# An attention and routed-FFN block: transposed scores one slot earlier, q projected behind them, three row buffers

**Profiler page.** How to read it: one execution, slowest core, us unless ns; L and a number is a source line. 1 busy time by engine, 2 the same in 40 slices (tenths; PEclk the granted TensorE clock), 3 DMA queues, 4 the chain that set the end, 5 groups by cost and what they waited for, 6 DMA issues and landing times.

```text
span 569.7 us, 11638 instructions
## 1 busy us (share of the span) xinstructions
PE 459.9 (81%) x4137; PEld 364.0 (64%) x4137; DVE 431.3 (76%) x987; ACT 293.4 (51%) x425; POOL 213.2 (37%) x233
## 2 busy tenths in 40 slices
PE   5627589889889889899889998898407999999950
PEld 4325467668668667667666777566306988888850
DVE  3657547798898898998888997785622799999960
ACT  1253157456466465465464674356204777677630
POOL 8422022323343343343242353213330044455475
PEclk9957679999999999999999999899656999999995
DMA  8596596596897898898899787723359514470111
GB/s 259 180 120 85 74 133 86 101 151 77 165 143 157 164 136 165 169 134 170 165 112 186 151 116 156 159 99 108 96 188 355 197 37 149 160 281 5 38 55 55
DMA packets 58793, 78.87 MB, mean 138 GB/s; under 512 B 6880, under 2 KB 47457, under 8 KB 58737
## 3 DMA queue, kind: packets, MB, share of 16 engines
q1 hardware_dynamic: 53632, 60.94, 57.9%
q0 software_dynamic: 4288, 16.80, 7.7%
q10 hardware_dynamic: 816, 0.39, 0.3%
HBM read 34.12 MB, written 18.96 MB: 93 GB/s over the span
## 4 chain that ended last, share of the span: by engine, by line
PE 35%; issue 27%; POOL 14%; DVE 10%; DMA 9%; ACT 2%; SPq 2%; POOLq 1%; ACTq 0%; DVEq 0%
DMA sorted_scratch<-comb,pos 5%; POOL out L1461 5%; PE ps_s L463 5%; PE ps_t L489 5%; POOL tile_rows L1454 5%; PE ps_o L506 4%; PE ps_s L443 3%; PE ps_t L443 3%; DVE mx L1110 2%; PE ps_o L507 1%; DVE z L988 1%; PE ps_c L410 1%; SPq L318 1%; DMA ks<-parts_k 1%; PE ps_a L524 1%
## 5 line engine op out<-in xcount | busy, mean ns | idle before, releaser
L1110 DVE TENSOR_REDUCE mx<-ps_s 128x2 f32<-128x512 f32 (+1 forms) x192 | 123.7, 684 | 38.6 <-PE ps_s L443 37.5
L867 ACT ACTIVATE p_all<-ps_t 128x1024 f32<-128x1024 f32 x93 | 95.1, 1023 | 98.4 <-PE ps_t L443 97.8
L463 PE MATMUL ps_s<-ks,qs 96*128 96x256 bf16 (+1 forms) x512 | 74.5, 255 | 37.2 <-issue 28.6
L463 PEld LDWEIGHTS ps_s<-ks,qs 96*128 96x128 bf16 x512 | 40.0, 101 | 54.1 <-issue 41.2
L489 PE MATMUL ps_t<-qs,ks 99*128 99x128 bf16 (+1 forms) x496 | 58.3, 251 | 4.6 <-DMA qs<-mx_rows 3.6
L443 PE MATMUL ps_s<-future_b,ident_b 128*128 128x256 bf16 (+1 forms) x192 | 61.8, 322 | 0.0
L1363 POOL TENSOR_TENSOR comb<-z,xs 128x512 f32<-128x512 f32 x16 | 20.4, 1276 | 102.8 <-DMA sorted_scratch<-comb,pos 62.2
L1454 POOL TENSOR_TENSOR tile_rows<-tile_rows 128x512 f32<-128x512 f32 x18 | 26.2, 1456 | 64.6 <-DVE tile_rows L1295 64.5
L489 PEld LDWEIGHTS ps_t<-qs,ks 99*128 99x128 bf16 x496 | 38.5, 99 | 15.0 <-issue 5.4
L1351 POOL TENSOR_TENSOR ln_rs<-ln_ve,neg_half 128x2 f32<-128x2 f32 x32 | 22.7, 711 | 66.8 <-DVE ln_ve L967 66.6
L410 PE MATMUL ps_s<-down_w,hid_hi 128*128 128x256 f32 x144 | 41.5, 288 | 4.6 <-DVE hid_lo L1275 4.6
(11 more groups left out here) (208 smaller groups left out, 1229.0 us busy)
## 6 DMA issues: line engine op xcount, KB each, us to landing
qs<-parts_q SPq DMA_DIRECT2D x96, 128.0 KB
ks<-parts_k SPq DMA_DIRECT2D x96, 128.0 KB
tile_rows<-sorted_scratch SPq DMA_DIRECT2D x9, 1026.0 KB, 9.7
rows<-mod_rows_scratch SPq DMA_DIRECT2D x16, 384.0 KB, 4.2
tile_rows<-sorted_scratch SPq DMA_DIRECT2D x9, 512.0 KB, 6.6
xs<-x SPq DMA_DIRECT2D x16, 256.0 KB, 6.0
comb<-mod_rows_scratch SPq DMA_DIRECT2D x32, 128.0 KB, 4.8
sorted_scratch<-wa SPq DMA_DIRECT2D x1, 1026.0 KB, 7.6
```

The costliest lines, as they stand in the source:

```text
L463: pe.matmul(ps_s[:, n * width:(n + 1) * width], qs[b.third][0:R, h, tile * P:(tile + 1) * P], ks[b.third][0:R, h, 0:width], start=n % a_ba ...
L867: act.activation((p0, p1)[tile][:, h0:h0 + n, :], scores_t(b, c)[:].rearrange("p (h s) -> p h s", h=n), ACT.Exp, scale=SCALE).then_inc(exp ...
L1110: dve.tensor_reduce(mx[:, tile, h0:h0 + n], ps_s[:, 512 * bank:512 * (bank + 1)].rearrange("p (h k) -> p h k", h=n), AX_X, ALU.max).then_i ...
```

**Timings so far.**

- median of three runs: 574.53 us (572.4 to 578.16)
- profiled execution: 571.48 us, span 569.7 us
- TensorE (PE) busy: 459.9 us, 81%
- VectorE (DVE) busy: 431.3 us, 76%
- ScalarE (ACT) busy: 293.4 us, 51%
- GpSimd (POOL) busy: 213.2 us, 37%
- mean granted TensorE clock: 0.917
- DMA share, stretches of 28 us between 142 and 342 us: 0.78 to 0.96
- granted clock in the same stretches: 1.00

**Task.**

```python
mod = silu(c) @ wmod                                   # sa, ca, ga, sb, cb, gb; |ga|, |gb| >= 0.25
h = layernorm(x) * (1 + ca) + sa
q = h @ w_dq.T @ w_uq.T                                # 16 heads of 16
k, v = split(h @ w_dkv.T @ w_ukv.T)                    # through 64 compressed columns
x = x + ga * (softmax(q @ k.T / 4 + causal_mask) @ v) @ w_out.T
h = layernorm(x) * (1 + cb) + sb
e = argmax(h @ Wg.T)                                   # expert 0: gelu, expert 1: relu
x = x + gb * (ffn_e(h))                                # 256 -> 512 -> 256
```

**Patch.** On TensorE the six transposed score chunks of a batch move one slot forward: chunk 5 of at(4) takes the place of chunk 4, and chunks 0 to 4 of at(3) lie in one step. The maxima are turned, and q is projected, right behind that chunk 5, ahead of the compression. The turned maxima use bank `ps_a` in place of `ps_c`. ScalarE and VectorE follow the new order. VectorE's second modulation is cut into two functions, and the second statistics and the first of the two move up. `comb` and `pos` have three buffers.

```diff
-        comb = [early(f"comb{i}", [P, TT, ROW]) for i in range(2)]
+        comb = [early(f"comb{i}", [P, TT, ROW]) for i in range(3)]
-        BANK = dict(..., MT=ps_c, RANK=ps_c, ...)
+        BANK = dict(..., MT=ps_a, RANK=ps_c, ...)
 # TensorE
             def step(at):
                 s_chunk(at(2), 0)
-                st_chunk(at(4), 4)
-                compress(at(1), ("AT", at(5)), ("K", at(2)))
+                st_chunk(at(4), 5)
+                turn_maxima(at(3), ("AT", at(5)), ("K", at(2)), ("MT", at(4)))
                 project_q(at(1), ("T1", at(1)))
+                compress(at(1), ("MT", at(3)), ("AT", at(5)), ("K", at(2)))
                 s_chunk(at(2), 1)
-                turn_maxima(at(3), ("OP", at(5)), ("MT", at(4)))
-                st_chunk(at(4), 5)
                 values(at(4), 2, ("PVa", at(4)))
+                st_chunk(at(3), 0)
                 expand_k(at(1), ("CKV", at(1)))
...
                 s_chunk(at(2), 2)
                 values(at(4), 3)
-                st_chunk(at(3), 0)
+                st_chunk(at(3), 1)
...
-                st_chunk(at(3), 1)
+                st_chunk(at(3), 2)
...
-                st_chunk(at(3), 2)
+                st_chunk(at(3), 3)
                 values(at(3), 0, ("PVb", at(4)))
                 s_chunk(at(2), 5)
-                st_chunk(at(3), 3)
+                st_chunk(at(3), 4)
 # ScalarE
-                exponentials(at(4), 4)
+                exponentials(at(4), 5)
+                maxima_rows(at(3))
+                q_first(at(1))
                 ckv_hi(at(1))
-                q_first(at(1))
-                maxima_rows(at(3))
-                exponentials(at(4), 5)
                 q_second(at(1))
                 k_first(at(1))
+                exponentials(at(3), 0)
                 values_copy(at(4), 1)
                 k_second(at(1))
-                exponentials(at(3), 0)
+                exponentials(at(3), 1)
                 v_copy(at(1))
-                exponentials(at(3), 1)
+                exponentials(at(3), 2)
...
 # VectorE
                 later_stats(at(0))
+                q_rest(at(1))
                 ckv_low(at(1))
                 row_max(at(2), 1)
-                q_rest(at(1))
                 later_normalise(at(0))
+                second_stats(at(5))
                 row_max(at(2), 2)
                 k_rest(at(1))
                 place(at(6))
-                second_stats(at(5))
+                scale_2(at(5))
                 row_max(at(2), 3)
...
-                modulate_2(at(5))
+                shift_2(at(5))
 # GpSimd, add_attn (number_rows, put_rows, place, load_last_gate alike)
-                wait(pool, put[b.pair], 32 * b.turn)
+                wait(pool, put[b.third], 32 * b.round)
```

More of the change, by code:

```diff
@@ L32, in __init__ @@
         self.n, self.pair, self.third = n, n % 2, n % 3
-        self.turn = n // 2
+        self.turn, self.round = n // 2, n // 3
         self.off = not 0 <= n < batches
@@ L107, in block_kernel @@
         offset = sb("offset", [P, TT])
-        pos = [sb(f"pos{i}", [P, TT], I32) for i in range(2)]
+        pos = [sb(f"pos{i}", [P, TT], I32) for i in range(3)]
         ints = sb("ints", [P, NT * TJ], I32)
@@ L199, in block_kernel @@
             "wq_done w_hi w_lo blank ones_ready consts_ready tables_ready tables_made".split())
-        rows_in0, rows_in1, last_in0, last_in1, q_in0, q_in1, k_in0, k_in1, maxrows_in = (sem(n) for n in
-            "rows_in0 rows_in1 last_in0 last_in1 q_in0 q_in1 k_in0 k_in1 maxrows_in".split())
+        rows_in0, rows_in1, q_in0, q_in1, k_in0, k_in1, maxrows_in = (sem(n) for n in
+            "rows_in0 rows_in1 q_in0 q_in1 k_in0 k_in1 maxrows_in".split())
         z1_ready, t1_done, h32_ready, h_hi_ready, h_lo_ready = (sem(n) for n in
@@ L213, in block_kernel @@
             "scaled_ready g_ready margin_ready firsts_ready count_ready offset_ready rank_done pos_ready".split())
-        number_ready, sorted0, sorted1, gap_slot_ready, g_filled, rest_filled = (sem(n) for n in
-            "number_ready sorted0 sorted1 gap_slot_ready g_filled rest_filled".split())
+        number_ready, gap_slot_ready, g_filled, rest_filled = (sem(n) for n in
+            "number_ready gap_slot_ready g_filled rest_filled".split())
         st1, mv1, ve1, rs1, st2, mv2, ve2, rs2 = (sem(n) for n in
@@ L225, in block_kernel @@
         g_in, rest_in, out_stored = ([sem(f"{n}{i}") for i in range(TILES)] for n in ("g_in", "rest_in", "out_stored"))
-        x_in, rows_in, last_in, put = (x_in0, x_in1), (rows_in0, rows_in1), (last_in0, last_in1), (sorted0, sorted1)
+        x_in, rows_in = (x_in0, x_in1), (rows_in0, rows_in1)
+        last_in, put = ([sem(f"{n}{i}") for i in range(3)] for n in ("last_in", "sorted"))
         q_in, k_in = (q_in0, q_in1), (k_in0, k_in1)
@@ L238, in block_kernel @@
         ST_OF_GROUP = (2, 3, 5, 6)
-        BANK = dict(CKV=ps_a, K=ps_a, OT1=ps_a, AT=ps_a, T1=ps_b, Q=ps_b, V=ps_b, MT=ps_c, RANK=ps_c, OT0=ps_c, OP=ps_c,
+        BANK = dict(CKV=ps_a, K=ps_a, OT1=ps_a, AT=ps_a, T1=ps_b, Q=ps_b, V=ps_b, MT=ps_a, RANK=ps_c, OT0=ps_c, OP=ps_c,
                     PVa=ps_o, PVb=ps_o)
@@ L303, in load_last_gate @@
                     sp.wait_ge(w_lo, ALL_SPLITS)
-                wait(sp, put[b.pair], 32 * b.turn)
+                wait(sp, put[b.third], 32 * b.round)
                 for t in range(TT):
-                    sp.dma_start(comb[b.pair][:, t, 2 * D:3 * D], rows_dram[b.n:b.n + 1, 3 * D:4 * D].to_broadcast([P, D])
-                                 ).then_inc(last_in[b.pair], 16)
+                    sp.dma_start(comb[b.third][:, t, 2 * D:3 * D], rows_dram[b.n:b.n + 1, 3 * D:4 * D].to_broadcast([P, D])
+                                 ).then_inc(last_in[b.third], 16)
             def stack(b, part, side, parts, stacked, ready, done):
@@ L391, in _ @@
             sp.dma_start(gap_rows[:, :, 0:D], some[:, 0:D].unsqueeze(1).to_broadcast([P, TJ, D])).then_inc(g_filled, 16)
-            for n in range(2):
-                sp.wait_ge(put[n], 16 * NB)
+            for n in range(3):
+                sp.wait_ge(put[n], 32 * ((NB - n + 2) // 3))
             sp.wait_ge(g_filled, 16)
@@ L654, in step @@
                 s_chunk(at(2), 0)
-                st_chunk(at(4), 4)
-                compress(at(1), ("AT", at(5)), ("K", at(2)))
+                st_chunk(at(4), 5)
+                turn_maxima(at(3), ("AT", at(5)), ("K", at(2)), ("MT", at(4)))
                 project_q(at(1), ("T1", at(1)))
+                compress(at(1), ("MT", at(3)), ("AT", at(5)), ("K", at(2)))
                 s_chunk(at(2), 1)
-                turn_maxima(at(3), ("OP", at(5)), ("MT", at(4)))
-                st_chunk(at(4), 5)
                 values(at(4), 2, ("PVa", at(4)))
+                st_chunk(at(3), 0)
                 expand_k(at(1), ("CKV", at(1)))
-                rank(at(6), ("MT", at(3)), ("OP", at(5)), ("RANK", at(7)))
+                rank(at(6), ("OP", at(5)), ("RANK", at(7)))
                 s_chunk(at(2), 2)
                 values(at(4), 3)
-                st_chunk(at(3), 0)
+                st_chunk(at(3), 1)
                 expand_v(at(1), ("Q", at(1)))
                 s_chunk(at(2), 3)
-                turn_values(at(4), 1, ("K", at(1)), ("AT", at(5)))
-                turn_values(at(4), 0, ("RANK", at(6)), ("MT", at(3)), ("OP", at(5)))
-                st_chunk(at(3), 1)
+                turn_values(at(4), 1, ("K", at(1)), ("MT", at(3)), ("AT", at(5)))
+                turn_values(at(4), 0, ("RANK", at(6)), ("OP", at(5)))
+                st_chunk(at(3), 2)
                 turn_z1(at(0), ("V", at(1)))
@@ L869, in step @@
             def step(at):
-                exponentials(at(4), 4)
+                exponentials(at(4), 5)
+                maxima_rows(at(3))
+                q_first(at(1))
                 ckv_hi(at(1))
-                q_first(at(1))
-                maxima_rows(at(3))
-                exponentials(at(4), 5)
                 q_second(at(1))
                 k_first(at(1))
+                exponentials(at(3), 0)
                 values_copy(at(4), 1)
                 k_second(at(1))
-                exponentials(at(3), 0)
+                exponentials(at(3), 1)
                 v_copy(at(1))
-                exponentials(at(3), 1)
+                exponentials(at(3), 2)
                 modulate(at(0))
                 attn_hi(at(4))
-                exponentials(at(3), 2)
+                exponentials(at(3), 3)
                 h_high(at(0))
-                exponentials(at(3), 3)
+                exponentials(at(3), 4)
                 values_copy(at(3), 0)
@@ L978, in second_stats @@
                     return
-                stats(b, 1, comb[b.pair][:, :, D:2 * D], x1_ready, b.n + 1)
+                stats(b, 1, comb[b.third][:, :, D:2 * D], x1_ready, b.n + 1)
             def normalise(b):
@@ L990, in normalise, with scale_2 @@
                 ins.then_inc(z1_ready, 1)
-            def modulate_2(b):
+            def scale_2(b):
```

(23 more changed lines are left out.)

**Estimate beforehand.** Bound in sixteen pipelined steps of about 21 us, with TensorE, VectorE and DMA nearly full and the stack started late. Gains of 1.3 to 1.6 us less costs of 0.4 to 0.6, net 0.9 in 13 steps: 562 us, range 553 to 573.

**After the run.** Run time went down by 3.4%.

The changed kernel takes 556.07 us in the median (553.72 to 559.09), beside 575.37 us for the kernel before on the same chips: ratio 0.966, 95% interval 0.961 to 0.971, or some 19 us less. The two profiled executions are closer together than the medians: 559.09 us (span 557.3) against 571.48 (span 569.7), as the one before was a quick one of its kind and the one after a slow one of its own. The traces therefore account for 12.4 us of the 19.

A forecast was written before the change was run, and what follows sets the result against it.

The forecast's parts named there:

- issued 1.2 us earlier: Sync queue, each step: q and k stack issued near 261.1 instead of 262.36 us, saving 1.2 us.
- TensorE's idle time before the first chunk: TensorE, 1.57 us idle before a step's first score chunk, said to end when the stacked q and k land.
- The queue now waits for the q parts: Sync queue: after the move the stack waits for q parts, themselves about 0.5 us sooner without compression ahead.
- GpSimd's wait for the scatter: GpSimd, 37.8 us in six waits, removed by the third buffer; reaching VectorE's normalisation, some 1.2 us a step.
- the first gain: Each step: 1.2 us saved by issuing the q and k stack earlier.
- the two gains: Earlier stack and third buffer, each some 1.2 us a step, overlapping to 1.3 to 1.6 us less.
- the sum: Per full step: 1.3 to 1.6 us less, 0.4 to 0.6 more, net 0.9 us in each of 13.
- the way to the other side: Maxima's small transfer lands 2 us late behind gate and row loads, TensorE stands: 578 us; slower by over 1% 0.08.
- Half a microsecond a step: Cost of 0.4 to 0.6 us a step: VectorE awaiting q parts before its second maximum, and maxima landing late.
- The earliest landing assumed: Maxima hardly landed before 6.3 us into the step, while transposed scores 0 come near 5.6 us.
- Twelve microseconds of gain: Whole kernel: net 0.9 us in each of 13 full steps, or 12 us of 574.5.

**Why the prediction was right on the side and short on the size.**

The main cause of the 19 us is that the q and k stack is issued earlier, together with two parts that let the rest of the step follow. The first of the stack's twelve transfers was issued 5.81 to 5.83 us after a step's first score chunk, behind the last transposed scores of an older batch, and is issued 4.53 to 4.57 us after it now, while what follows that issue takes 15.8 us before and 15.9 now, in the mean of eight steps. With the old order restored, and three row buffers and the modulation in two slots kept, the kernel took 576.8 us, no better than the 574.0 of before beside it, and TensorE stood 13.5 us at its first chunks between 142 and 330 us. With the new order alone it took 566.5 us: 7.5 us are gained, but the steps are 21.7 us long and not 20.5, though the stack is issued as early. The third buffer or the second slot alone added nothing to that (566.1 and 570.4 us); the two together brought 556.1.

- **The stack was forecast to be issued 1.2 us earlier, 4.55 us into the step.** Right: 4.55 us, in a profiled step of the changed kernel. It was also right that TensorE's idle time before the first chunk would end with it: 12.8 us in seven waits between 142 and 330 us before, 0.7 in three after. The profile names nothing that ended those waits; that it was the landing of q and k rests on the kernel, whose first chunk waits for it, and on their end with the earlier issue. The queue now waits for the q parts, as forecast: 24.9 us in nine steps.
- **The third buffer was forecast to take away GpSimd's wait for the scatter and, overlapping with the first gain, some 1.2 us a step of VectorE's.** The wait is gone (56.1 us in nine steps before) and VectorE's wait with it (8.9 us in eight). But the two gains do not add and do not merely overlap. The buffer without the order gains nothing. With the order, it gains nothing while the second modulation lies in one slot (566.5 us with two buffers, 566.1 with three), and 14 us when it lies in two: the changed kernel with two buffers takes 570.4 us instead of 556.1, and there TensorE waits 9.0 us for VectorE between 142 and 330 us.
- **The slot of the second modulation was left out of the sum.** This is the term that was wrong: it stood at nothing and is worth 10 us, as with it undone the kernel took 566.1 us. The order and the third buffer, the two terms that the sum had, gave 8 us and not the 12 forecast for them; the rest of the 19 is the slot's. 566 us would have been inside the stated range as well, so the range does not tell the two apart. The slot is also what kept the way to the other side, the maxima landing late behind the gate and row loads, from happening. That way was real. With the loads alone held back 2 us, TensorE waited 23.4 us for the maxima in eight steps of a profiled execution of 583.9 us, and all the gain was gone (ratio 1.001 to the kernel before). With the modulation in one slot but gates and x loaded ahead of the rows, the kernel took 555.3 us. So the slot pays by its transfers, not by its arithmetic.
- **Half a microsecond a step was set against the gain, for VectorE's wait for the q parts and for the maxima landing late.** Its size hangs on that slot. In the changed kernel it is next to nothing: between 142 and 330 us TensorE waits 0.2 us for the maxima in nine steps, and VectorE 0.5 us, once, for the first part of q. With the modulation in one slot TensorE waits 11.8 us for the maxima in eight steps, 1.5 us a step. The earliest landing assumed, 6.3 us into the step, was too late: the scores began 5.94 us into it with no wait. The step is 1.1 us shorter by its first chunks (21.58 to 20.47) and 1.3 by its scatters (21.83 to 20.49), not 0.9.
- **The time was forecast at 562 us, range 553 to 573, and is 556.07.** Twelve microseconds of gain were named; the medians show 19, the two profiled executions 12.4. Of the latter, 4.8 us by the scatters (6.4 by the first score chunks) come while the pipeline fills, for which the sum had no term, 10.7 (8.9) in eight steady steps, and some 3 us are given back at the end. How much of the medians' further 7 us is in which stage stays open, as each kernel has one trace.

The page "DMA: Bandwidth & Descriptors" of the Trainium skill, section "Queues, rings and completion order", says that each DMA engine goes round the queues it has work for, a packet at a time. By that alone a 24 KB transfer on ScalarE's queue should get its turns beside the sync queue's loads. The traces set a bound on that: it was in time 2.86 us after its issue in the changed kernel, and came 6.78 us after it in the worst step with the loads under way. What the 3.9 us between are made of was not tried.

**What to carry to other kernels.**

In a pipeline where three engines are nearly full, ask of every long transfer chain what its issue waits for; here moving the last transposed scores 4 us forward, with q projected right behind them, moved the stack by 1.26 us and, once two other limits were out of the way, the step by 1.1 to 1.3. Then look at what the new order brings close together: a small transfer that a matmul waits for needs the bulk loads issued well ahead of it, and the order of three lines on the sync queue was worth the same 10 us as rearranging VectorE. Parts of a change can be worthless singly and needed together (the third buffer and the second slot: 566.1 and 570.4 us one by one, 556.1 both), so take back each one from the whole as well as trying it alone.

**What the runs showed of the hardware beyond the forecast.**

- Two shifts of 128x256 with two inputs in SBUF took 1.90 us with GpSimd's subtraction beside them (kernel before) and 0.87 us ahead of it (changed kernel); between 142 and 330 us the mean of one was 989 ns against 478. The page "SBUF — State Buffer" of the Trainium skill, section "Terms", says that VectorE and GpSimd share a pair of ports by an exclusive lock held for a whole instruction; the trace agrees in kind. It cost the kernel no time: with the shift at a mean of 820 ns, and gates and x loaded first, it took 555.3 us.
- With the modulation in one slot, TensorE stood 3.87 us up to 194.50 us and 1.87 us up to 237.94. Behind each of these waits the granted clock fell to the lower of its two levels, 1.2 GHz of 2.4: 0.50 between 196 and 198 us and between 240 and 242, and 1.00 again from 200 and from 244. The two steps, of 24.8 and 22.9 us, have a mean of 0.93, their neighbours of 20.5 to 21.3 us 1.00. TensorE was busy 20.96 us in the first, against 19.46 in the step behind it, so a wait cost more than its own length. Not every wait did it: one of 1.67 us in the same kernel and three of 2.14 to 2.16 in the kernel before stand in stretches at 1.00. With the loads held back the clock over 188 us was 0.93.
- A transfer's place in time mattered more than its size. The same 78.87 MB are moved before and after, and holding 896 KB of loads back by 2 us a step undid the gain of 19 us (ratio 1.001).
